# Attention with a top-115 threshold: three counting rounds for four, another first guess, heads of layer 0 by groups

## The diff under test

The counting rounds become three (six stages). The aim of the counts moves from 110.5 to 111. A row whose count is within 4 of the aim keeps its guess: it replaces both ends of the bracket, so the interpolation gives the guess itself (the width in counts is held at 1 or more for the division). The guess itself becomes a ninth candidate beside the eight below it, so nine counts are resolved.

The first guess is now the mean plus 0.275 standard deviations, as estimated: VectorE takes the variance of each key row (a feature over the 288 tokens), GpSimd squares the queries into the experts' buffer zT, and TensorE sums, for each query, squares times variances over the head's features; GpSimd takes the root, once per image. The mean of the scores now comes from the same key statistics (column T of the keys), and the token sum ahead of layer 1's keys goes. Sign tiles on ScalarE per group are 7, 9, 7 (before 6, 9, 4, 7); the other tiles are counted on VectorE.

The scores of a part of a group are issued and reduced as one step ("part"). In layer 0, squares and weights go four heads at a time, with the next group's scores issued ahead of this group's values.

```diff
-STAGES = 7
-
-BEGIN = (0, 12, 24, 39, 52, 64, 77)
+COUNTS = 3
+MARK = COUNTS + 1
+PROBS = COUNTS + 2
+STAGES = COUNTS + 3
+
+BEGIN = (0, 13, 25, 38, 50, 63)
 PERIOD = 18
 FOUND = 1
-ACT_COUNTS = {1: 6, 2: 9, 3: 4, 4: 7}
+ACT_COUNTS = {1: 7, 2: 9, 3: 7}
 POOL_SUBS = (0, 1, 3, 4, 6, 7)
-AIM = TOPK - 4.5
-HITS = 3.5
-SPREAD = 1 / 2.75
-START = 0.28
+AIM = TOPK - 4
+NEAR = 4
+START = 0.275
 REACH = 120
 SLOPE = 111
 WORK = 3
+
+
+def parts_of_group():
+
+    return ((0, HPG), (HPG, HPG), (2 * HPG, 1))
 
 
 def attention1():
@@ -104,19 +111,25 @@
         for k in range(STAGES):
             start = i * PERIOD + BEGIN[k]
             out.append((start, -k, 0, ("enter", i, k)))
-            out += [(start + t, -k, 1, ("tile", i, k, t)) for t in range(GT)]
-            if 0 < k < 5:
+            if k == 0:
+                out += [(start + first, -k, 1, ("part", i, first, count)) for first, count in parts_of_group()]
+            else:
+                out += [(start + t, -k, 1, ("tile", i, k, t)) for t in range(GT)]
+            if 0 < k <= COUNTS:
                 out.append((start + GT - 1, -k, 2, ("leave", i, k)))
 
...
+        if i % NG == 0:
+            out.append((i * PERIOD + GT - 3, 0, 2, ("spread1", i // NG)))
...
-    out = []
-    for h in range(NH + 2):
-        out.append(("head0", b, h))
-        g, last = divmod(h - HPG - 1, HPG)
-        if g >= 0 and last == 0:
-            out.append(("y_copy", 0, b, g))
-        if g >= 0 and last == (1 if g < NG - 1 else 0):
-            out.append(("y_norm", 0, b, g))
-    return out
+    def after_values(g):
+        return [("values0", b, g), ("y_copy", 0, b, g)]
+
+    return [("scores0", b, 0), ("weigh0", b, 0), ("scores0", b, 1), *after_values(0), ("weigh0", b, 1), ("scores0", b, 2), ("y_norm", 0, b, 0),
+            *after_values(1), ("weigh0", b, 2), ("y_norm", 0, b, 1), *after_values(2), ("y_norm", 0, b, 2)]
...
-    return norm(2, b) + [("token_sum", 2, b)] + qkv(1, b)
+    return norm(2, b) + qkv(1, b)
...
-                step(pool.memset(factor[:, n:n + 1], (START + z) * SPREAD))
+                step(pool.memset(factor[:, n:n + 1], START + z))
...
-                step(pool.tensor_tensor(spread[:, cs], smax[:, b, cs], mean, ALU.subtract))
+                w = bracket[:, b, :, 0, cs]
+                step(pool.tensor_tensor(w, spread[:, b, cs].unsqueeze(1).to_broadcast([P, 3, GT]),
+                                        factor[:].unsqueeze(2).to_broadcast([P, 3, GT]), ALU.mult))
+                settle()
+                pool.tensor_tensor(w, w, mean.unsqueeze(1).to_broadcast([P, 3, GT]), ALU.add).then_inc(sem("guess_ready", i), 1)
                 pool.tensor_scalar(nbias[:, b, cs], smax[:, b, cs], -1.0 / TINY, None, ALU.mult).then_inc(sem("nbias_ready", i), 1)
-                settle()
-                w = bracket[:, b, :, 0, cs]
-                step(pool.tensor_tensor(w, spread[:, cs].unsqueeze(1).to_broadcast([P, 3, GT]),
-                                        factor[:].unsqueeze(2).to_broadcast([P, 3, GT]), ALU.mult))
-                settle()
-                pool.tensor_tensor(w, w, mean.unsqueeze(1).to_broadcast([P, 3, GT]), ALU.add).then_inc(sem("guess_ready", i), 1)
...
-                step(pool.tensor_scalar(side[:, 0, cs], now[:, 1, :], 0.0, None, ALU.is_gt))
-                step(pool.tensor_scalar(side[:, 1, cs], now[:, 1, :], 0.0, None, ALU.is_le))
+                step(pool.tensor_scalar(side[:, 0, cs], now[:, 1, :], -NEAR - 0.25, None, ALU.is_gt))
+                step(pool.tensor_scalar(side[:, 1, cs], now[:, 1, :], NEAR + 0.25, None, ALU.is_le))
...
+                pool.tensor_scalar(diff[:, b, 0, 1, cs], diff[:, b, 0, 1, cs], 1.0, None, ALU.max).then_inc(sem("bracket_ready", i), 1)
                 pool.tensor_tensor(diff[:, b, 1, 1, cs], bracket[:, b, 1, 1, cs], diff[:, b, 0, 0, cs], ALU.mult).then_inc(sem("bracket_ready", i), 1)
 
             def spread_last(b):
 
                 loaded(pool, "att1")
+                if b:
+                    filled(pool, "spread1", b - 1)
                 for g in range(NG):
                     emptied(pool, "qk", 1, b, g)
                     pool.tensor_tensor(last_queries[:, b, g, :, :], own_rows[:],
                                        queries[:, b, g, 2 * P:T].unsqueeze(1).to_broadcast([P, HPG, TXT]), ALU.mult).then_inc(sem("last_ready", b), 1)
+                for g in range(NG):
+                    step(pool.tensor_tensor(squares[:, g, :], queries[:, b, g, :], queries[:, b, g, :], ALU.mult))
+                pool.wait_ge(sem("last_ready", b), NG)
+                last = last_queries[:, b, :, :, :].rearrange("p g h n -> p g (h n)")
+                step(pool.tensor_tensor(last_squares, last, last, ALU.mult))
+                pool.wait_ge(sem("key_stats", b), NG)
+                settle()
+                pool.tensor_tensor(key_var[:], own_rows[:, :, 0].unsqueeze(1).to_broadcast([P, NG, HPG]),
+                                   keys[:, b, :, T + 1].unsqueeze(2).to_broadcast([P, NG, HPG]), ALU.mult).then_inc(sem("squares_ready", b), 1)
+
+            def deviations(b):
+
+                emptied(pool, "spread1", b)
+                s = spread[:, b, :]
+                step(pool.tensor_tensor(s, s, half[:, 0:1].to_broadcast([P, TILES]), ALU.pow))
...
+            def spread1(b):
+
+                pe.wait_ge(sem("squares_ready", b), 1)
+                p = bank("spread1", b)
+                for g in range(NG):
+                    at = g * GT
+                    for c in range(2):
+                        pe.matmul(p[:, at + c * HPG:at + (c + 1) * HPG], squares[:, g, c * P:(c + 1) * P], key_var[:, g, :], start=True, stop=True)
+                    mm = pe.matmul(p[:, at + 2 * HPG:at + GT], last_squares[:, g, :], keys[:, b, g, T + 1:T + 2], start=True, stop=True)
+                full(mm, "spread1", b)
...
-                    ins = dve.tensor_scalar(keys[:, b, j - NG, 0:T + 1], p[:, 0:T + 1], b_qk[:, j:j + 1], None, ALU.add)
-                out_of(ins, "qk", i, b, j)
+                    out_of(dve.tensor_copy(queries[:, b, j, :], p[:, 0:T]), "qk", i, b, j)
+                    return
+                g = j - NG
+                out_of(dve.tensor_scalar(keys[:, b, g, 0:T], p[:, 0:T], b_qk[:, j:j + 1], None, ALU.add), "qk", i, b, j)
+                emptied(dve, "qk", i, b, j)
+                step(dve.bn_stats(stats[:, b, g, :], keys[:, b, g, 0:T]))
+                settle()
+                dve.bn_aggr(keys[:, b, g, T:T + 2], stats[:, b, g, :]).then_inc(sem("key_stats", b), 1)
...
-                dve.wait_ge(sem("bracket_ready", i), r)
+                dve.wait_ge(sem("bracket_ready", i), 2 * r)
...
+                if r == COUNTS:
+                    step(dve.tensor_tensor(below[:, cs, 8], bracket[:, b, 1, 0, cs], q, ALU.subtract))
...
-                step(dve.tensor_tensor(hit8[:], count_of[:].unsqueeze(1).to_broadcast([P, GT, 8]),
-                                       bracket[:, b, 0, 1, cs].unsqueeze(2).to_broadcast([P, GT, 8]), ALU.is_equal))
-                settle()
-                dve.tensor_reduce(hits[:, b, g:g + 1], hit8[:].rearrange("p t k -> p (t k)"), AX.X, ALU.add).then_inc(sem("hits_ready"), 1)
-                step(dve.tensor_tensor(below8[:, cs, :], below8[:, cs, :], hit8[:], ALU.mult))
-                settle()
-                step(dve.tensor_reduce(thr[:, b, cs], below8[:, cs, :], AX.X, ALU.add))
+                step(dve.tensor_tensor(hit9[:], count_of[:].unsqueeze(1).to_broadcast([P, GT, 9]),
+                                       bracket[:, b, 0, 1, cs].unsqueeze(2).to_broadcast([P, GT, 9]), ALU.is_equal))
+                settle()
+                dve.tensor_reduce(hits[:, b, g:g + 1], hit9[:].rearrange("p t k -> p (t k)"), AX.X, ALU.add).then_inc(sem("hits_ready"), 1)
+                step(dve.tensor_tensor(below[:, cs, :], below[:, cs, :], hit9[:], ALU.mult))
+                settle()
+                step(dve.tensor_reduce(thr[:, b, cs], below[:, cs, :], AX.X, ALU.add))
 
             def copy_hits(i):
...
-                    step(dve.tensor_scalar(count_of[:], iota8[:], -1.0, HITS, ALU.mult, ALU.add))
+                    step(dve.tensor_scalar(count_of[:, 0:8], iota8[:], -1.0, NEAR - 1.0, ALU.mult, ALU.add))
+                    step(dve.memset(count_of[:, 8:9], float(NEAR)))
```

More of the change, by code:

```diff
@@ L106, in attention1 @@
             out.append((start, -k, 0, ("enter", i, k)))
[L107 to L108 removed]
+            if k == 0:
[3 more added lines that the diff above has]
+            if 0 < k <= COUNTS:
                 out.append((start + GT - 1, -k, 2, ("leave", i, k)))
+        marked, probs = i * PERIOD + BEGIN[MARK] + GT, i * PERIOD + BEGIN[PROBS] + GT
         for t in range(GT - 2, GT):
[L112 to L115, removed]
+            out.append((marked - GT + t + 2, -MARK, 2, ("next8", i, t)))
+        out.append((marked + 1, -MARK, 3, ("pick", i)))
+        out.append((marked + 1 + FOUND, -MARK, 4, ("found", i)))
```

(75 more changed lines are left out.)

39 lines of the change are left out of this document (17 added, 22 removed).

## The computation

```python
# layer 1, attention: 12 heads of 16, 288 x 288 scores in each
top_k = max(1, int(0.4 * tgt_len))                 # 115
kth = jax.lax.top_k(attn_weights, top_k)[0][..., -1:]
sparse_weights = jnp.where(attn_weights >= kth, attn_weights, min_val)
attn = jax.nn.softmax(sparse_weights, axis=-1)
out = jnp.einsum('bhqk,bhkd->bqhd', attn, v)
```

## Where the time went without the edit

| | |
|---|---|
| time, median of three | 450.51 us (449.94 to 453.58) |
| the profiled execution | 449.42 us, span 447.3 us |
| busy TensorE (PE) | 319.8 us, 71% |
| busy VectorE (DVE) | 264.0 us, 59% |
| busy ScalarE (ACT) | 202.8 us, 45% |
| busy GpSimd (POOL) | 124.8 us, 28% |
| mean granted clock of TensorE | 0.763 of full |
| chain that ended last | PE 50%, DVE 27%, ACT 7%, issue 6%, POOL 6%, DMA 3% |

### One profiled run, no edit

How to read it: one execution, slowest core, us unless ns; L and a number is a source line. 1 busy time by engine, 2 the same in 40 slices (tenths; PEclk the granted TensorE clock), 3 DMA queues, 4 the chain that set the end, 5 groups by cost and what they waited for, 6 DMA issues and landing times.

```text
span 447.3 us, 6452 instructions
## 1 busy us (share of the span) xinstructions
PE 319.8 (71%) x1974; PEld 225.5 (50%) x1974; DVE 264.0 (59%) x930; ACT 202.8 (45%) x558; POOL 124.8 (28%) x317
## 2 busy tenths in 40 slices
PE   3398888668969576984364671626796997679993
PEld 2274666556657344652132340314475675457772
DVE  6632455651243344669889898794967684334615
ACT  3011143533002165497587796953556558114230
POOL 6761000100002023167437354351540320002001
PEclk9765799966968599595558565575687796989998
DMA  6900000011000300000000000073000000000000
GB/s 186 245 7 2 0 1 1 1 50 58 0 2 0 106 2 0 0 1 1 0 1 2 0 2 1 2 207 76 2 1 1 0 1 2 0 1 20 2 0 20
DMA packets 8746, 11.27 MB, mean 25 GB/s; under 512 B 3124, under 2 KB 6790, under 8 KB 8710
## 3 DMA queue, kind: packets, MB, share of 16 engines
q1 hardware_dynamic: 8006, 10.61, 9.1%
q0 software_dynamic: 704, 0.23, 0.4%
HBM read 10.40 MB, written 0.44 MB: 24 GB/s over the span
## 4 chain that ended last, share of the span: by engine, by line
PE 50%; DVE 27%; ACT 7%; issue 6%; POOL 6%; DMA 3%; SPq 0%; POOLq 0%; DVEq 0%; ACTq 0%
PE banks L1177 8%; PE banks L1161 7%; PE banks L985 6%; PE banks L996 4%; DVE marks L1527 4%; DVE ps L1582 3%; PE banks L959 3%; PE banks L1063 3%; PE banks L1076 3%; ACT signs L802 3%; DVE below L1549 3%; DVE work L1527 3%; DVE score_store L1509 2%; POOL score_store L579 2%; PE banks L1110 2%
## 5 line engine op out<-in xcount | busy, mean ns | idle before, releaser
L802 ACT ACTIVATE signs<-score_store,bracket 128x288 bf16<-128x288 f32 x156 | 81.7, 527 | 35.7 <-DVE bracket L1522 34.6
L1110 PE MATMUL banks<-ident,ps 128*128 128x128 f32 x162 | 39.0, 381 | 27.5 <-DVE ps L1582 27.4
L664 POOL TENSOR_SCALAR var<-moments 128x3 f32<-128x3 f32 x10 | 3.1, 313 | 177.7 <-DVE moments L1345 177.7
L1110 PEld LDWEIGHTS banks<-ident,ps 128*128 128x128 f32 x162 | 24.4, 189 | 44.7 <-DVE ps L1582 41.9
L1177 PE MATMUL banks<-score_store,zT 128*128 128x192 f32 (+1 forms) x192 | 41.6, 367 | 5.1 <-DVE xhat L1638 5.1
L1582 DVE SCALAR_TENSOR_TENSOR ps<-score_store,thr,es 128x288 f32<-128x288 f32 x54 | 29.8, 555 | 13.8 <-ACT es L773 13.2
L1177 PEld LDWEIGHTS banks<-score_store,zT 128*128 128x128 f32 (+1 forms) x192 | 29.3, 179 | 15.0 <-issue 12.6
L673 POOL TENSOR_TENSOR work<-score_store,work 128x288 f32<-128x288 f32 x36 | 27.1, 755 | 27.6 <-DVE work L1527 26.4
L781 ACT ACTIVATE psT<-banks 128x384 f32<-128x384 f32 x54 | 25.8, 485 | 18.5 <-PE banks L1110 18.2
L985 PE MATMUL banks<-xT,w_qk 96*128 96x288 f32 (+1 forms) x96 | 32.1, 490 | 0.8 <-DVE xT L1379 0.8
L1161 PE MATMUL banks<-xT,score_store 96*128 96x288 f32 x128 | 31.9, 408 | 0.0
(11 more groups left out here) (193 smaller groups left out, 622.2 us busy)
## 6 DMA issues: line engine op xcount, KB each, us to landing
score_store<-in_w_z SPq DMA_DIRECT2D x8, 192.0 KB, 5.2
score_store<-in_w_u SPq DMA_DIRECT2D x8, 192.0 KB, 5.8
w_qk<-in_w_qk SPq DMA_DIRECT2D x2, 576.0 KB, 5.8
score_store<-in_w_up SPq DMA_DIRECT2D x2, 576.0 KB
score_store<-in_w_dn SPq DMA_DIRECT2D x2, 576.0 KB
score_store<-in_rows SPq DMA_DIRECT2D x1, 640.0 KB, 4.0
score_store<-in_rows SPq DMA_DIRECT2D x1, 384.0 KB, 4.7
out<-xhat SPq DMA_DIRECT2D x2, 192.0 KB, 2.0
```

The source lines that it names most:

```text
L802: act.activation(signs[:, n % 2, :], scores[:, b, at, 0:T], ACT.Sign, scale=-1.0, bias=bracket[:, b, 0, 0, at:at + 1], accum_out=bracket[: ...
L1110: mm = pe.transpose(p[:, kc * P:(kc + 1) * P], ps[:, n % PR, kc * P:(kc + 1) * P], ident[:])
```

## A guess before measuring

VectorE's in-order queue was taken to bound layer 1's attention between 200 and 280 us; 18 us removed less 3 us added gives 15 us, so 450.5 - 15 = 435.5 us, range 426 to 446.

## On the chip

Change in run time: +1.9%.

| | median | range | runs |
|---|---|---|---|
| kernel before | 451.65 us | 449.94 to 453.58 | 4 |
| changed kernel | 458.74 us | 456.83 to 462.02 | 4 |

The ratio is 1.019, with an interval of 1.014 to 1.0241. The forecast was 435.5 us. A second chip gave 460.56 against 448.98 us, 1.0258 (1.0196 to 1.032). Ratios leave out executions that are over 1.5% longer than the fastest of the same kernel; no execution of the table is one.

What follows compares the result with a forecast made beforehand.

Steps and rivals of the forecast that it cites:

- The grouped heads of layer 0: Layer 0's squares and weights, four heads at a time: same instructions, only different waits, priced 0, give or take 3 us.
- 18 us less 3 us is 15 us on the bounding queue: VectorE, attention of layer 1: 36 counting tiles fewer at 504 ns save 18.1 us; six key statistics add 3 us.
- Over 233 us a slot is 1.3 us: Step order, ending 14 slots of 179 earlier: at 1.3 us a slot, the order alone promises up to 18 us.
- The small terms: Added work: key statistics on VectorE, about 0.5 us each; squares on GpSimd, about 4 us per image; 18 small matmuls.
- The rival with its 570 us: Layer 1: a row outside the nine counts triggers a group's exact selection, near 120 us, about 570 us; slower overall 0.08.

## Review

### Why the prediction was wrong

The forecast was 435.5 us, 15 us faster; the kernel became 1.9% slower, 458.74 against 451.65 us. Two of its steps failed, and they are separate. The main cause of the slowdown is where the steps stand in the list that orders the engines: with five empty steps per image added to that list, and nothing else, the changed kernel took 450.34 us for 460.56.

**"The grouped heads of layer 0 keep the same instructions and only wait differently: I give them 0, give or take 3 us." This step failed, and it holds the main cause of the slowdown.** The grouped list has 15 steps per image for 20. The order of all engines is made by counting steps: two fixed counts cut image 1's list (21 and 27 steps after its first head), and a weave spreads one list over the other in proportion to their lengths. With 5 steps fewer, the projection, normalization and transposes of image 1 came ahead of image 0's experts, and the first four expert steps of image 1 ahead of or among image 0's input to layer 1, the first waiting 6.6 us for its weights. Image 0's first expert matmul moved from 104.2 to 118.5 us and the first row maximum of layer 1 from 145.1 to 164.8 us. With nothing but five empty steps per image put into the list, which add no instruction to any engine, the changed kernel took 450.34 us, where it took 460.56 us unedited on the same chip. Lowering only the two counts by 5 gave 456.06 us (ratio 1.0142 to the kernel before). From image 0's experts on, that kernel's order is the one with the empty steps, so the proportional weave of layer 0's steps has its share. That blocks of four heads are slow in themselves was the rival. The kernel with the empty steps kept the blocks, and with a ratio of 1.0008 (0.9973 to 1.0043) it leaves them some 2 us, where the kernel with single heads has 0.9968 (0.9933 to 1.0004). Late entry alone is not the size of the loss either: the kernel before with both counts raised by 5 had its first row maximum at 164.1 us too, and its ratio is 1.0089. The diff showed both lists and left the two counts alone; counting the entries would have been enough to ask.

**"18 us less 3 us is 15 us on the bounding queue": this step, the price of the removed counts on VectorE, failed too. The work left and the time stayed.** With layer 0 head by head again, the three rounds and the new first guess took 448.58 us against 449.0, a ratio of 0.9968 (0.9933 to 1.0004). The term was wrong in its price, not in its count of tiles. VectorE was 88 to 90% busy between 200 and 280 us, and I took it for the one bound. In the kernel with three rounds and single heads, one group's selection follows the one before by 29.2, 27.8, 24.8, 41.1 and 24.5 us. In the 27.8 us from 248.7 to 276.4 us, ScalarE's and VectorE's full stretches follow each other. ScalarE around the change from one to the other (start, duration, instruction, and the idle time before it with what ended it):

```profile
264.59 0.49 ACT L809 ACTIVATE psT<-banks 128x384 f32<-128x384 f32 x1
264.96 0.55 ACT L830 ACTIVATE signs<-score_store,bracket 128x288 bf16<-128x288 f32 x1
...
270.41 0.53 ACT L830 ACTIVATE signs<-score_store,bracket 128x288 bf16<-128x288 f32 x1 [4.81 <-DVE bracket L1561]
```

From 249.5 to 265.6 us ScalarE runs signs, exponentials and copies end to end, and until 261.6 us VectorE waits for exponentials five times, 4.6 us in all. From there to 277.2 us VectorE runs marks, eight-maxima and row maxima without a gap, and ScalarE idles 4.8 us and, up to 277.2 us, another 3.3 us, until the next guess has come through VectorE's queue. The removed counts on VectorE lay beside the exponentials: 9.1 us less work between 220 and 367 us, and waiting for exponentials up from 9.7 to 18.7 us. Giving VectorE four tiles per group back from ScalarE put its waits down to 7.8 us, took 6 us off ScalarE, and moved the time from the first selection to the last only from 147.3 to 145.8 us. The chain of work that ended last moved over as well: between 220 and 367 us ScalarE's signs and exponentials had 8.6% of it with four rounds and 18.9% with three. And one of the intervals, the 41.1 us (42.4 before), holds image 0's output projection and the experts of layer 1, and TensorE leads there with 30.2 busy us of 41; fewer counts could not have shortened it much.

The Trainium skill ("PSUM — Partial Sum Buffer", section "Engine vs sequencer instructions") says that the queues of ScalarE, VectorE and GpSimd are strictly first in, first out. The trace agrees: a sign waits 4.8 us on a guess of three small operations that stand behind a marking stage. GpSimd had written the last input of that guess by 264.6 us, and VectorE began it at 269.2 us.

**"Over 233 us a slot is 1.3 us, so the order alone promises up to 18 us."** This estimate, which backed the 15 us, failed in its price of a slot. Fourteen slots did leave the end: from the last row maximum to the last selection it is 88.5 us for 108.1. But a slot has no fixed price. With single heads and three rounds the row maxima, which start the groups at the same slots as before, took 134.2 us from the first to the last for 114.1, and the first selection, fourteen slots earlier in the order, came at 219.5 us where it came at 219.7 us with four rounds. From it to the last it took 147.3 us for 147.6. What the end gained, the longer slots before it gave back. That the slots ahead of the first selection are long because image 1's steps are woven in there, and must be done before group 3 starts, is read from the order; no run tests it.

**The small terms.** Statistics of the keys were forecast at 0.5 us each and took 0.46 us and 0.18 us. The squares were forecast at about 4 us per image and took 3 x 0.67 and 0.83, together 2.8 us. The root, which I gave no price, took 4.65 us per image. A bracket update's eight operations took 206 to 319 ns each before, not 250 to 320; their sum, 2.1 us, is the forecast's. Squares and root together hardly mattered: without them the kernel with single heads took 446.83 us for 448.58, ratio 0.9978 for 0.9968.

**The rival with its 570 us**, a group that falls back to the exact selection, did not happen. The exact selection takes its eight-maxima on a line of its own, which has no instruction in the changed kernel's trace; the only eight-maxima over 288 scores there are the 54 of the marking stages (L1584, x54), nine for each of six groups.

What stays open: what would shorten the 25 to 29 us of a group. Relieving VectorE alone and shifting tiles between the two engines both left them nearly as they were; relieving both in the same stretch, or another order of the stages, was not tried. Nor was the issuing and reducing of scores four tiles at a time undone by itself: the row maxima now stand in blocks of 1.5 us in VectorE's queue, one of them ahead of the guess for which ScalarE waits 4.8 us, so some of the gain may have gone there. How the ten microseconds of list positions divide between counts and weave is known only roughly.

### What to carry to other kernels

Where an order is made from counts of steps, a change of the step list is a change of the whole schedule: before pricing the instructions, write down where the cut points now fall, and pad or scale the counts if the list is to be only refined. An engine that is 90% busy over a window may still not be the bound if another one is full in the half where it waits: price a removed operation by what its engine does right after it, and look for waits that would take the freed time. When work leaves and time doesn't, compare that engine's waits in the same window first; here 9.1 us of VectorE's work became 9.0 us of waiting for ScalarE.

### What the hardware showed unexpectedly

A root on GpSimd, taken as a power, gets much longer with each further column, though the columns are few. In the kernel with single heads (line, engine, operation, count, total, mean ns):

```profile
L684 POOL TENSOR_TENSOR spread<-spread,half 128x27 f32<-128x27 f32 x2 | 9.3, 4652 | 5.9 <-DVE spread L1438 5.9
...
L692 POOL TENSOR_TENSOR std<-var,half 128x3 f32<-128x3 f32 x10 | 9.1, 911 | 0.8
```

The power over 27 columns takes 4652 ns and over 3 columns 911 ns, (4652 - 911) / 24 = 156 ns for each further column. The same instruction as a multiplication over 27 columns, in the kernel that leaves out the root, took 231 ns. The Trainium skill ("GPSIMD Engine Reference", section "4.1 Engine selection") puts ordinary two-input element work there at about twice VectorE's time; the subtraction over 128x288 agrees roughly, 755 ns on GpSimd for 505 ns on VectorE in the kernel before (medians 790 and 457), and the power is far from it.
